# Routing and attention preparation of a fused attention and mixture-of-experts layer rearranged

## The diff under test

The logits of all four blocks are turned by four whole transposes in place of four products with a folding matrix, and between the two halves of chunk 5. One product with a 128x16 matrix makes the norms of all four blocks, after chunk 7, in place of two with 64x8. The slot offsets that are added to the ranks by a product are bf16, as is their weight. The capacity is tested on the two picked slots of a token and not on all eight. The shares come from tanh and from GpSimd. Copies and products on ScalarE and VectorE are reordered, and GpSimd no longer waits for the last turn before `split_shared(3)`.

```diff
-    NR = slice(3 * R, 3 * R + 8)
+    NR = slice(3 * R, 3 * R + 4 * B)
-        slot0 = sb("slot0", [P, E, NT])
-        slot_end = sb("slot_end", [P, E, NT])
-        half = sb("half", [2 * R, 8])
+        slot0 = sb("slot0", [P, E, NT], BF16)
+        half = sb("half", [P, 4 * B])
-            ysq = room.enter_context(nc.sbuf_tensor("ysq", [2 * R, B // 2, S], F32))
-            norm_parts = room.enter_context(nc.sbuf_tensor("norm_parts", [P, B // 2, S], F32R))
+            ysq = room.enter_context(nc.sbuf_tensor("ysq", [P, S], F32))
+            norm_parts = room.enter_context(nc.sbuf_tensor("norm_parts", [P, S], F32R))
...
 (GpSimd)
-            pool.wait_ge(xnT_turned, B)
             split_shared(3)
+            def route_weights():
+                pool.wait_ge(e2_ready, 1)
+                after(G.tensor_scalar(row1[:, :, 0], th[:, :], -0.5, 0.5, ALU.mult, ALU.add))
+                after(G.tensor_tensor(row2[:, :, 0], row1[:, :, 0], e2[:, :], ALU.mult))
+            pool.wait_ge(second_ready, 1)
+            G.tensor_scalar(ends[:, :, :], experts[:, :, :], float(CAP), float(CAP), ALU.mult, ALU.add
+                            ).then_inc(ends_ready, 1)
             route_places()
+            route_weights()
...
 (ScalarE)
             silu_chunk(2)
+            silu_chunk(3)
             turned_hi(2)
             round_shared(3)
+            turned_hi(3)
+            silu_chunk(4)
             act.wait_ge(lgT_zeroed, 1)
             copy_logits(0)
-            turned_hi(3)
             copy_logits(1)
-            silu_chunk(3)
-            copy_logits(3)
-            silu_chunk(4)
             keep_y()
             square_y(0)
             square_y(1)
             silu_chunk(5)
             square_y(2)
             square_y(3)
+            y_hi(0)
             silu_chunk(6)
-            n_hi(0)
-            y_hi(0)
             silu_chunk(7)
             act.wait_ge(e2_asked, 1)
-            C.activation(e2[:, :], m2[:, :], ACT.Exp).then_inc(e2_ready, 1)
+            C.activation(e2[:, :], m2[:, :], ACT.Exp)
+            C.activation(th[:, :], m2[:, :], ACT.Tanh, scale=0.5).then_inc(e2_ready, 1)
+            n_hi()
             y_hi(1)
+            y_hi(2)
             n_left(0)
             first_n_right()
+            exps(0, range(TG - 1))
             n_left(1)
-            n_hi(1)
-            y_hi(2)
-            exps(0)
+            exps(0, [TG - 1])
...
 (VectorE, route_slots)
-                then(V.tensor_tensor(over[:, :, :], pos[:, :, :], slot_end[:, :, :], ALU.is_ge))
-                then(V.scalar_tensor_tensor(out=flat(slot[:, :, :]), in0=flat(over[:, :, :]),
-                                            scalar=float(2 * NO_SLOT), in1=flat(pos[:, :, :]),
-                                            op0=ALU.mult, op1=ALU.add))
-                for k in range(2):
-                    last = V.tensor_tensor(pick[:, k, :, :], chosen[:, k, :, :],
-                                           slot[:, :, :].rearrange("p e t -> p t e"), ALU.mult)
-                then(last)
+                every = pos[:, :, :].rearrange("p e t -> p t e").rearrange("p (o t) e -> p o t e", o=1)
+                then(V.tensor_tensor(pick[:, :, :, :], chosen[:, :, :, :], every.to_broadcast([P, 2, NT, E]), ALU.mult))
                 then(V.tensor_reduce(slot_f[:, :, :], pick[:, :, :, :], AX_X, ALU.add))
-                V.tensor_scalar(slot_i[:, :, :], slot_f[:, :, :], float(NO_SLOT), None, ALU.min
-                                ).then_inc(slots_ready, 1)
+                dve.wait_ge(ends_ready, 1)
+                then(V.tensor_tensor(over[:, :, :], slot_f[:, :, :], ends[:, :, :], ALU.is_ge))
+                V.scalar_tensor_tensor(out=slot_i[:, :, :], in0=over[:, :, :], scalar=float(NO_SLOT),
+                                       in1=slot_f[:, :, :], op0=ALU.mult, op1=ALU.max).then_inc(slots_ready, 1)
-            def route_weights():
...
 (VectorE, order)
             mult_chunk(2)
+            mult_chunk(3)
+            turned_lo(3)
+            copy_logits(2)
             dve.wait_ge(rstd_ready, len(PASSES))
-            mark(V.tensor_tensor(std[:, :], ve[:, 0, :], rstd[:, 0, :], ALU.mult))
-            turned_lo(3)
-            settle()
+            then(V.tensor_tensor(std[:, :], ve[:, 0, :], rstd[:, 0, :], ALU.mult))
             mark(V.tensor_tensor(rms[:, :], std[:, :], rstd[:, 1, :], ALU.mult))
-            copy_logits(2)
-            mult_chunk(3)
+            copy_logits(3)
             mult_chunk(4)
             settle()
             route_logits()
             route_best()
             route_first()
+            mult_chunk(5)
             route_next()
-            mult_chunk(5)
             route_second()
             route_chosen()
             mult_chunk(6)
             mult_chunk(7)
-            n_lo(0)
             route_slots()
-            route_weights()
+            n_lo()
             y_lo(0)
             y_lo(1)
             n_right(1)
-            n_lo(1)
...
 (TensorE)
-            def fold_logits():
-                pe.wait_ge(lgT_copied, B - 1)
-                pe.wait_ge(lgT_copied_dve, 1)
+            def turn_logits():
+                pe.wait_ge(lgT_copied, 2)
+                pe.wait_ge(lgT_copied_dve, 2)
                 pe.wait_ge(silu_ready, 4)
                 for j in range(TG):
-                    last = M(lg_ps[:, B * E * j:B * E * (j + 1)], lgT[:, P * j:P * j + P],
-                             fold[:, :, :].rearrange("p g e -> p (g e)"), start=True, stop=True)
+                    last = nc.tensor.transpose(bank[0][:, P * j:P * j + P], lgT[:, P * j:P * j + P], ident[:, :])
                 last.then_inc(lg_done, 1)
-            def norms(p):
-                pe.wait_ge(ysq_ready, 2 * p + 2)
-                M(norm_b[p][NR, :], half[:, :], ysq[:, p, :], start=True, stop=True).then_inc(n_done, 1)
+            def norms():
+                pe.wait_ge(ysq_ready, B)
+                M(norm_b[NR, :], half[:, :], ysq[:, :], start=True, stop=True).then_inc(n_done, 1)
                 M(rank_ps, tri[:, :], s, start=True, stop=False)
-                M(rank_ps, ones_f[0:1, :], slot0[0:1, :, :], start=False, stop=True)
+                M(rank_ps, ones_bf[0:1, :], slot0[0:1, :, :], start=False, stop=True)
...
             project(3)
-            pe.wait_ge(dve_const, 1)
-            fold_logits()
-            up_of_block(0, 5)
+            up_of_block(0, 5, between=turn_logits)
             up_of_block(0, 6)
-            norms(0)
             up_of_block(0, 7)
-            norms(1)
+            norms()
             ranks()
             down_first_block(range(0, TG - 1))
             scores(0)
```

More of the change, by code:

```diff
@@ L135, in moe_attention_kernel @@
         e_ids_i = sb("e_ids_i", [P, E], I32)
-        row_pairs = sb("row_pairs", [P, 4])
-        lo_rows = sb("lo_rows", [P, 2])
+        row_pairs = sb("row_pairs", [P, 2 * B])
+        lo_rows = sb("lo_rows", [P, B])
+        lo_pairs = sb("lo_pairs", [P, B // 2])
         minus_lo = sb("minus_lo", [P, 1])
-        first_two = [row_pairs[:, i:i + 1] for i in (0, 2)]
-        last_two = [row_pairs[:, i:i + 1] for i in (1, 3)]
+        first_two = [row_pairs[:, 2 * g:2 * g + 1] for g in range(B)]
+        last_two = [row_pairs[:, 2 * g + 1:2 * g + 2] for g in range(B)]
         seg = sb("seg", [P, E * NT])
@@ L146, in moe_attention_kernel @@
         slot0_i = sb("slot0_i", [P, E, NT], I32)
-        slot0 = sb("slot0", [P, E, NT])
-        slot_end = sb("slot_end", [P, E, NT])
-        half = sb("half", [2 * R, 8])
+        assert CAP % (2 * R) == 0 and (E - 1) * CAP < 256 * 2 * R
+        slot0 = sb("slot0", [P, E, NT], BF16)
+        half = sb("half", [P, 4 * B])
         rw_raw = sb("rw_raw", [E, D])
-        fold = sb("fold", [P, B, E])
         U_raw = sb("U_raw", [P, R])
@@ L180, in moe_attention_kernel @@
         m2 = sb("m2", [P, NT])
-        i1 = sb("i1", [P, NT])
-        i2 = sb("i2", [P, NT])
+        experts = sb("experts", [P, 2, NT])
+        i1, i2 = experts[:, 0, :], experts[:, 1, :]
+        ends = sb("ends", [P, 2, NT])
         e2 = sb("e2", [P, NT])
-        e2p = sb("e2p", [P, NT])
+        th = sb("th", [P, NT])
         incl = sb("incl", [P, E, NT])
         pos = sb("pos", [P, E, NT])
-        over = sb("over", [P, E, NT])
-        slot = sb("slot", [P, E, NT])
+        over = sb("over", [P, 2, NT])
         pick = sb("pick", [P, 2, NT, E])
@@ L253, in moe_attention_kernel @@
         y_b = [bank[4], bank[6], bank[5], bank[7]]
-        norm_b = [bank[6], bank[7]]
+        assert B * R == P
+        norm_b = bank[6]
         first_down_b = down_b[1]
@@ L274, in moe_attention_kernel @@
         assert 4 * E == P // B
-        lg_ps = bank[0][:, 0:NT * E]
+        lg_ps = bank[0][:, :].rearrange("p (j g i) -> p j g i", j=TG, g=B)[:, :, :, 0:E]
         rank_cols = slice(NT * 2 * E, NT * 3 * E)
@@ L299, in moe_attention_kernel @@
         fill_set, fill_zeroed = sem("fill_set"), sem("fill_zeroed")
-        ones_set = sem("ones_set")
```

(85 more changed lines are left out.)

## What the kernel has to compute

```python
xn = _layernorm(x)                       # x: 4 blocks of 512 tokens, 128 wide
# attention, for each block
y = xn @ U                               # 128 -> 32
n = sum(y * y, -1)
attn = softmax(-(n_i + n_j - 2 * y_i . y_j))
att = attn @ xn
# routed experts: 8 experts, top 2, capacity 320 of the 2048 tokens
xr = xn * rsqrt(mean(xn * xn) + eps)
probs = softmax(xr @ router_w.T)
topk_p, topk_i = top_k(probs, 2)
rw = topk_p / sum(topk_p)                # the two shares of a token
dispatch = the first 320 tokens of each expert, in order of tokens
routed = scatter_add(((silu(xg @ rg[e]) * (xg @ ru[e])) @ rd[e]) * rw)
# shared expert, 128 -> 1024 -> 128
shared = (silu(xn @ sg) * (xn @ su)) @ sd
out = x + att + shared + routed
```

## Baseline

| what | value |
|---|---|
| median of 3 runs | 161.39 us |
| the profiled execution's own time, and its span | 160.85 us, 159.2 us |
| TensorE matmul (PE) busy | 152.2 us, 96% |
| VectorE (DVE) busy | 122.4 us, 77% |
| ScalarE (ACT) busy | 104.4 us, 66% |
| GpSimd (POOL) busy | 80.0 us, 50% |
| share of PE in the chain that ended last | 90% |
| granted TensorE clock | 1.00 |
| 17 to 23 us: PE busy, DVE busy, ACT busy | 4.61, 5.20, 4.60 of 6.00 us |
| 23 to 31 us: PE busy, DVE busy, ACT busy | 8.00, 7.38, 7.38 of 8.00 us |

### Profiler output for the unedited kernel

How to read it: one execution, slowest core, us unless ns; L and a number is a source line. 1 busy time by engine, 2 the same in 40 slices (tenths; PEclk the granted TensorE clock), 3 DMA queues, 4 the chain that set the end, 5 groups by cost and what they waited for, 6 DMA issues and landing times.

```text
span 159.2 us, 3119 instructions
## 1 busy us (share of the span) xinstructions
PE 152.2 (96%) x971; PEld 134.7 (85%) x971; DVE 122.4 (77%) x298; ACT 104.4 (66%) x217; POOL 80.0 (50%) x92
## 2 busy tenths in 40 slices
PE   6899969999999999999999999999999999999992
PEld 6757745599999988888878999999999999878992
DVE  5899979999943679998897776686687686645971
ACT  3359878998756669767865559899686566343200
POOL 7541300117777777877800001688988866364000
DMA  4999999961111114355129600224042211109485
GB/s 126 270 278 118 200 304 348 341 206 46 40 63 59 33 63 150 97 192 166 32 76 281 185 0 2 87 90 123 27 123 58 56 43 33 27 27 276 108 282 165
DMA packets 26350, 20.72 MB, mean 130 GB/s; under 512 B 2301, under 2 KB 22296, under 8 KB 26336
## 3 DMA queue, kind: packets, MB, share of 16 engines
q1 hardware_dynamic: 24544, 17.89, 42.0%
q0 software_dynamic: 1792, 2.65, 5.5%
HBM read 12.36 MB, written 7.92 MB: 127 GB/s over the span
## 4 chain that ended last, share of the span: by engine, by line
PE 90%; DVE 4%; DMA 3%; SPq 1%; ACT 0%; issue 0%
PE bank L1155 16%; PE bank L1157 15%; PE bank L1156 15%; PE bank L1305 9%; PE bank L1238 9%; PE bank L1350 5%; PE bank L1352 5%; PE bank L1351 5%; DMA acc<-in_L_attn_x_dram 3%; PE bank L1223 2%; PE bank L1366 2%; PE bank L1377 2%; PE bank L1206 1%; DVE xnT_lo L856 1%; DVE stats L819 1%; DVE std L1061 1%
## 5 line engine op out<-in xcount | busy, mean ns | idle before, releaser
L637 ACT ACTIVATE silu<-bank 128x512 f32<-128x512 f32 (+1 forms) x64 | 33.3, 520 | 29.4 <-PE bank L1157 29.0
L531 POOL DMA_INDIRECT slots_dram<-row,slot_i x32 | 34.7, 1084 | 15.8 <-issue 15.8
L979 DVE TENSOR_TENSOR bank<-bank,silu 128x320 f32<-128x320 f32 (+1 forms) x48 | 27.1, 565 | 15.6 <-ACT silu L637 12.6
L550 POOL DMA_INDIRECT routed_dram<-eo,xg x24 | 23.0, 959 | 11.5 <-DVE eo L1019 6.3
L985 DVE TENSOR_TENSOR hid_lo<-bank,hid_hi 128x320 fp32r<-128x320 f32 (+1 forms) x48 | 26.3, 547 | 0.0
L1155 PE MATMUL bank<-xnT_hi,sw_hi 128*128 128x512 f32 x62 | 25.4, 410 | 0.0
L1157 PE MATMUL bank<-xnT_hi,sw_lo 128*128 128x512 f32 x62 | 24.5, 395 | 0.0
L1156 PE MATMUL bank<-xnT_lo,sw_hi 128*128 128x512 f32 x62 | 24.5, 395 | 0.0
L645 ACT CAST hid_hi<-bank 128x320 fp32r<-128x320 f32 (+1 forms) x48 | 22.9, 478 | 0.0
L538 POOL TENSOR_TENSOR ew_lo<-sw_raw,ew_hi 128x1024 fp32r<-128x1024 f32 x3 | 7.3, 2420 | 19.4 <-ACT ew_hi L661 19.4
L979 DVE TENSOR_TENSOR hid_s<-bank,silu 128x512 f32<-128x512 f32 x16 | 11.0, 689 | 6.3 <-PE bank L1157 5.2
(11 more groups left out here) (186 smaller groups left out, 315.6 us busy)
## 6 DMA issues: line engine op xcount, KB each, us to landing
sw_raw<-in_L_ffn_rg_dram SPq DMA_DIRECT2D x8, 256.0 KB, 2.9
sw_raw<-in_L_ffn_ru_dram SPq DMA_DIRECT2D x8, 256.0 KB, 3.6
rd_raw<-in_L_ffn_rd_dram SPq DMA_DIRECT2D x8, 256.0 KB, 3.4
routed_dram<-fill SPq DMA_DIRECT2D x1, 2048.0 KB, 12.3
routed<-routed_dram SPq DMA_DIRECT2D x8, 256.0 KB, 3.9
slots_dram<-fill SPq DMA_DIRECT2D x1, 1300.0 KB, 12.7
xg<-slots_dram SPq DMA_DIRECT2D x8, 130.0 KB, 2.2
row<-row SPq DMA_DIRECT2D x1, 1024.0 KB, 8.2
```

The lines of the kernel that those rows point to most:

```text
L531: G.indirect_dma_start(slots_dram, bass.IndirectOffsetOnAxis(slot_i[:, k, t:t + 1], 0), row[:, t, 0:RW], None, bounds_check=E * CAP - 1, o ...
L550: G.indirect_dma_start(routed_dram, bass.IndirectOffsetOnAxis(xg[0:n, e % XB, r, 1:2].bitcast(I32), 0), eo[0:n, e % 2, r, :], None, bounds ...
L637: C.activation(silu[:, q % 2, 0:n], gate_bank(q)[:, 0:n], ACT.Silu).then_inc(silu_ready, 1)
L979: V.tensor_tensor(hid, up[:, 0:n], silu[:, q % 2, 0:n], ALU.mult).then_inc(hid_ready, 1)
```

## Measured

New time over old: 0.9917, so faster.

| | before | after |
|---|---|---|
| median of 16 runs each | 161.27 us | 159.96 us (159.58 to 160.28) |
| ratio of the times | | 0.9917, 95% interval 0.9896 to 0.9939 |
| the profiled execution's own time, and its span | 160.85 us, 159.2 us | 160.17 us, 158.7 us |
| PE busy in the span | 152.2 us | 152.5 us |
| DVE busy in the span | 122.4 us | 120.0 us |

The change makes the kernel faster by 0.8% (0.6% to 1.0%), 1.31 us in the medians. The two profiled spans differ by only 0.5 us and are single executions. Their beginnings differ by chance as well: the third turn of normalized tokens, after which the programs part, starts at 16.30 us before and at 16.40 us after.

A forecast was written before the change was run, and what follows sets the result against it. TensorE bounds the kernel, but its 2.5 us saving is limited by VectorE's hidden products, so the first block's down product comes 1.6 us earlier: 161.4 - 1.6 = 159.8 us, range 158.7 to 160.9 us.

The forecast's parts named there:

- a gain of over 1%: Whole kernel: faster by over 1% was given chance 0.51, within 1% 0.42, slower by over 1% 0.07.
- TensorE's shorter list: TensorE before the first block's down product: 1.8 us of work removed, 0.7 us of waiting moved, 2.5 us if alone.
- near half a microsecond or more: TensorE's predicted wait before the ranks, and again before the down product, swallowing the rest of its 2.5 us.
- Routing was to start near 22.5 us: VectorE's stretch of routing and hidden products was to start near 22.5 instead of 23.44 us.
- the stalled product: VectorE's small std product before routing: its 1.21 us was to give way to the product of chunk 3.
- a second logit copy: On VectorE before routing: an added copy of about 0.7 us, counted against the earlier start.
- VectorE's stretch behind it: VectorE's routing steps and products of chunks 5 to 7, 23.44 to 30.09 us: same work, keeping its 6.65 us.
- The down product was to follow at once: First block: last hidden product ends near 29.15 us, down product starts about 29.2 us, 1.6 us earlier.
- the four turns of the logits: TensorE's turned logits: 1.05 - 0.47 = 0.58 us off its list.
- the offset product: TensorE's product for slot offsets: about 0.3 of its 0.41 us removed.
- The way to slower: Norm split, rows and low parts after chunk 7 exceed the down product's 5.36 us by 2.5 us: 162.3 us.
- The slack of the scatter: Slots are ready sooner, but the scatter has slack, so that brings nothing.

## Review

### Why the prediction was right

It said 159.8 us, 1.6 us less than before; 159.96 us was measured, 1.31 us less or 0.8%, so within 1%, where it had given the larger chance to a gain of over 1%. The main cause is as it was given: the down product of the first block starts 1.33 us earlier in the span (30.77 to 29.44 us), because VectorE's hidden products, for which it waits, end earlier and TensorE's own list no longer ends after them; behind it TensorE is nearly dense. Below, "from the turn" means from the start of the third turn of normalized tokens, after which the two programs part.

- **What sets the start after the change.** The prediction said that VectorE's routing and hidden products set it, and that TensorE's shorter list would end in waits. Both were seen. With one norm product added back (0.95 us of TensorE) the down product did not move, and the last addition of the kernel moved by 0.01 us. With one routing step carried out four times (0.97 us of VectorE) both came 0.97 us later, and the kernel took 160.91 in place of 159.95 us. TensorE waited 0.35 us before the ranks and 0.43 us before the down product, where "near half a microsecond or more" was said.
- **The sum.** Routing was to start near 22.5 us and started at 22.79 us. The two terms that the prediction names for this, 1.21 us off for the stalled product and about 0.7 us on for a second logit copy, give only 0.5 us, a start near 22.9 us; for the other 0.4 us it names nothing. VectorE's stretch behind it was taken as unchanged, 6.65 us, and was 6.50 us. The down product was to follow at once and did, after 0.15 us. What the change takes off TensorE's list was sized a little too high: the four turns of the logits took 0.63 us where 0.47 us was said, in place of 1.05 us, and the offset product 0.16 us in place of 0.41 us. The turns ended at 22.68 us, level with VectorE's product of chunk 4, and VectorE's gap before routing is 0.12 us where it is 0.03 us elsewhere, so they held routing up by 0.1 us at most.
- **Why routing starts earlier.** The prediction gave the stalled small product as the reason (std, 128x16, 1.29 us). It is about half of it. Counted from the turn routing starts at 6.39 in place of 7.14 us, 0.75 us earlier. With the old order put back in the changed kernel that product took 0.16 us, since it happened to start just ahead of a GpSimd instruction and not just behind it, and the last hidden product ahead of routing came 0.41 us earlier than in the kernel before, by way of the last low part of xn, the last projection, a logit copy and a late silu on ScalarE. The other 0.34 us come with the new order, in which VectorE's product of chunk 4 no longer waits for that silu; no run splits them further.
- **Neither half is enough.** Up to the attention of block 0 the change gains 0.88 us from the turn, and this is not a sum of parts. With the new early order alone in the kernel before, the attention came 0.18 us earlier, since TensorE's folding product, two norm products and fp32 offsets then close the chain. With everything but the new early order it came 0.44 us later, since the turned logits wait behind a half chunk that waits 1.38 us for a late silu, and the kernel took 161.53 us. Together they shorten both chains. The prediction asked which of the two chains ends later with the whole change made, and so did not fall into adding up parts.
- **What was not foreseen.** The prediction carried the whole gain of the down product to the end. By the starts in the timelines 1.25 us was won at the down product, 0.88 us was left at the attention of block 0 and 0.83 us at the last addition. 0.31 us of the loss lies before the scores of block 1, because the left norm rows for them stand behind three exponentials on ScalarE. There a wait of 0.07 us cost TensorE 0.31 us, since a product that has to wait no longer overlaps the one ahead of it. With those rows made first the 0.31 us came back, and the kernel took 159.66 in place of 159.95 us.
- **The way to slower** that was named, the late norm split holding up the scores, came true in this small form only. The scores of block 0 started without a wait, at 35.04 us.
- **The slack of the scatter.** The prediction said that earlier slots bring nothing. GpSimd's first scatter came at 32.48 in place of 35.33 us, and the gain from the turn did not grow behind it. But at the end the slack is small. In the profiled execution after the change the chain ended not with TensorE but with the routed rows, read back from 149.25 to 153.72 us and added by VectorE, and TensorE's share of the chain fell from 90% to 78%. In the second trace of the same kernel it ended with TensorE, and the last addition came equally late in both.
- **Tanh for the shares** cost ScalarE nothing that matters: one table load of 1.28 us, as before, exp 0.21 us, tanh 0.20 us, with no second load. The Trainium skill has this ("ScalarE: Activation LUTs", section on table sets: exp and tanh lie in one set), and the trace agrees.

That 159.8 us came so close is in part luck. The median spans fell by about 0.8 us (159.3 to 158.5 us), half of the 1.6 us forecast, and this is what the schedule explains (0.83 us by the traces). About 0.2 us more of the 1.31 us between the medians is time outside the span. What makes up the rest, and why that time differs, stays open.

### What to carry to other kernels

Where an engine waits for two chains, price a change by the later end of both, not by what it removes: here some 1.8 us were taken from TensorE's list, yet at the attention of block 0 reordering VectorE, ScalarE and GpSimd alone gained 0.18 us, the rest alone lost 0.44 us, and both together gained 0.88 us. An operation that is moved between two others inherits the waits of the one ahead of it, so list those waits (here a bank that a late silu still reads) before moving it. After such a change look for fresh waits just behind the stage; one line of ScalarE's order, moved ahead, was worth 0.3 us. And compare two traces from the last instruction that they share, by the same kind of start in both: the chain and the timeline put the start of the same product 0.18 us apart.

### What the runs showed of the hardware

A VectorE product of two 128x16 tiles in SBUF (std, a small step in scaling the logits) took 1.29 us in the kernel before and ended within 0.03 us of a GpSimd subtraction of 128x512 that had started 0.03 us ahead of it. The timeline of the kernel before:

```profile
18.67 1.29 DVE L1061 TENSOR_TENSOR std<-ve,rstd 128x16 f32<-128x16 f32 x1
```

```profile
18.64 1.29 POOL L498 TENSOR_TENSOR sw_lo<-sw_raw,sw_hi 128x512 fp32r<-128x512 f32 x1 [2.92 <-PE bank L1174]
```

With the old order put back in the changed kernel the same product started 0.07 us ahead of GpSimd's and took 0.16 us:

```profile
18.70 0.16 DVE L1060 TENSOR_TENSOR std<-ve,rstd 128x16 f32<-128x16 f32 x1
18.77 1.29 POOL L499 TENSOR_TENSOR sw_lo<-sw_raw,sw_hi 128x512 fp32r<-128x512 f32 x1 [2.96 <-PE bank L1171]
```

In the kernel after, two hidden products with one factor in PSUM ran beside GpSimd's subtraction (18.07 us) at their usual pace, 1.28 us for both. The Trainium skill says the same ("SBUF — State Buffer", section "Who interferes with whom"): a VectorE instruction with two inputs in SBUF contends with a GpSimd instruction that reads SBUF, one with at most one such input does not (outside the two-port modes), and the order of issue decides who is blocked. The traces agree with all three, each seen once, and 0.1 us in the time of arrival is the difference between 0.16 and 1.29 us.
